# Attention kernel with fills: value products four rounds back, fill products in pairs in the array's row halves, another VectorE order

**Profiler page.** How to read it: one execution, slowest core, us unless ns; L and a number is a source line. 1 busy time by engine, 2 the same in 40 slices (tenths; PEclk the granted TensorE clock), 3 DMA queues, 4 the chain that set the end, 5 groups by cost and what they waited for, 6 DMA issues and landing times.

```text
span 436.7 us, 7394 instructions
## 1 busy us (share of the span) xinstructions
PE 409.7 (94%) x2544; PEld 219.2 (50%) x2544; DVE 285.2 (65%) x634; ACT 295.2 (68%) x341; POOL 107.2 (25%) x115
## 2 busy tenths in 40 slices
PE   8987989999999999999999999999999999999894
PEld 7874634345544455455444554445545445453363
DVE  7645467355974778667876688577875656547455
ACT  3524377868786687768776778768777778688711
POOL 7274204200321023400450034202350043003201
PEclk9886889999999999999999999999999999999999
DMA  5399127943599229923796239922892089602021
GB/s 156 117 138 129 23 99 109 132 58 96 82 128 135 75 65 134 156 68 96 124 133 138 96 71 132 182 56 77 136 147 89 36 113 137 139 2 97 2 98 48
DMA packets 29325, 44.18 MB, mean 101 GB/s; under 512 B 3880, under 2 KB 15144, under 8 KB 29256
## 3 DMA queue, kind: packets, MB, share of 16 engines
q1 hardware_dynamic: 27040, 38.31, 51.9%
q0 software_dynamic: 1040, 3.70, 2.7%
q10 hardware_dynamic: 1200, 1.59, 2.4%
HBM read 14.17 MB, written 4.25 MB: 42 GB/s over the span
## 4 chain that ended last, share of the span: by engine, by line
PE 80%; DVE 5%; DMA 5%; issue 4%; ACT 3%; SPq 2%; ACTq 0%; DVEq 0%
PE o_acc L1073 27%; PE scores L1059 19%; PE work L1101 10%; PE work L1124 9%; PE work L1184 6%; PE work L1112 3%; ACT probs L540 3%; DMA k_stack<-parts 2%; DMA y_q<-in_L_cond_k_weight_dram 1%; PE work L1227 1%; PE work L1034 1%; SPq L275 1%; SPq L282 1%; DMA x_res<-in_L_cond_u_weight_dram 1%; PE work L1199 1%
## 5 line engine op out<-in xcount | busy, mean ns | idle before, releaser
L540 ACT ACTIVATE probs<-scores 128x1024 f32<-128x1024 f32 x256 | 247.5, 1024 | 88.3 <-PE scores L1059 88.3
L1073 PE MATMUL o_acc<-probs,v_aug 128*32 128x512 f32 x1024 | 124.2, 603 | 0.0
L1059 PE MATMUL scores<-q_stack,k_stack 50*128 50x512 f32 x512 | 97.7, 454 | 14.2 <-SPq L284 7.1
L1059 PEld LDWEIGHTS scores<-q_stack,k_stack 50*128 50x128 f32 x512 | 40.1, 186 | 88.5 <-ACT probs L540 63.7
L1073 PEld LDWEIGHTS o_acc<-probs,v_aug 128*32 128x32 f32 x1024 | 26.8, 109 | 59.6 <-issue 57.2
L1124 PE MATMUL work<-vs_w,x_t 128*128 128x512 f32 x192 | 53.6, 424 | 0.0
L421 POOL TENSOR_TENSOR squares<-parts 128x512 bf16<-128x512 f32 x30 | 31.2, 1041 | 72.6 <-ACT parts L524 72.6
L379 POOL TENSOR_TENSOR rstd<-var_eps,half 128x4 f32<-128x4 f32 x8 | 8.3, 1039 | 147.8 <-DVE var_eps L633 145.4
L1124 PEld LDWEIGHTS work<-vs_w,x_t 128*128 128x128 f32 x192 | 36.4, 199 | 13.5 <-issue 6.1
L1101 PE MATMUL work<-x_t,qk_w 128*128 128x512 f32 x168 | 43.0, 404 | 0.0
L429 POOL TENSOR_TENSOR res<-res,x_res 128x512 f32<-128x512 f32 x15 | 19.1, 1279 | 78.5 <-DVEq L820 78.5
(11 more groups left out here) (161 smaller groups left out, 454.4 us busy)
## 6 DMA issues: line engine op xcount, KB each, us to landing
q_stack<-parts SPq DMA_DIRECT2D x96, 128.0 KB, 6.2
k_stack<-parts SPq DMA_DIRECT2D x88, 128.0 KB, 8.1
x_res<-in_x_dram SPq DMA_DIRECT2D x8, 512.0 KB, 5.6
x_sb<-in_x_dram SPq DMA_DIRECT2D x7, 512.0 KB, 5.0
out_dram<-res POOLq DMA_DIRECT2D x7, 512.0 KB, 10.3
rows<-rows_dram SPq DMA_DIRECT2D x7, 384.0 KB, 4.0
rows<-in_cond_dram SPq DMA_DIRECT2D x8, 128.0 KB, 4.9
k_stack<-parts ACTq DMA_DIRECT2D x8, 128.0 KB, 9.4
```

The lines of the kernel that those rows point to most:

```text
L540: nc.scalar.activation(probs[:, r % RING, pair:pair + 2, :], scores[:, pair:pair + 2, :], ACT.Exp).then_inc(exp_done, 1)
L1059: last = nc.tensor.matmul(scores[:, 2 * (u % 2) + e, :], k_stack[top:top + ROWS, t % 2, head, kt * P:(kt + 1) * P], q_stack[top:top + ROWS ...
L1073: last = nc.tensor.matmul(o_acc[DV * j:DV * (j + 1), :], v_aug[:, kt, 4 * g + j, :], probs[:, r % RING, 2 * (j % 2) + j // 2, :], start=(k ...
```

**Starting point.**

| what | value |
|---|---|
| time, median of 3 runs | 437.66 us (436.49 to 441.76) |
| span of the profiled execution | 436.7 us |
| PE busy | 409.7 us (94%) |
| PEld (weight loads, overlapping PE) | 219.2 us (50%) |
| ACT busy | 295.2 us (68%) |
| DVE busy | 285.2 us (65%) |
| POOL busy | 107.2 us (25%) |
| chain that ended last | PE 80%, DVE 5%, DMA 5%, issue 4%, ACT 3% |

**Task.**

```python
def cond_ref(x, q_weight, k_weight, v_weight, w_weight, u_weight, styles, num_heads):
    # B, S, H = 8, 512, 256; 16 heads of d = 16
    s1, s2 = styles[:, :H], styles[:, H:]
    x = x * s1[:, None, :]
    x = (x - mean(x)) * rsqrt(var(x) + 1e-5)
    # dcoef(w, s) = rsqrt(sum over i of w^2 s^2 + 1e-8)
    q = heads(einsum('bsh,oh->bso', x, q_weight) * dcoef(q_weight, s1))
    k = heads(einsum('bsh,oh->bso', x, k_weight) * dcoef(k_weight, s1))
    skip = einsum('bsh,oh->bso', x, v_weight) * dcoef(v_weight, s1) * s2
    v = heads(skip)
    attn = softmax(einsum('bhqd,bhkd->bhqk', q, k) * d ** -0.5)
    out = merge(einsum('bhqk,bhkd->bhqd', attn, v))
    out = einsum('bsh,oh->bso', out, w_weight) * dcoef(w_weight, s2)
    skip = einsum('bsh,oh->bso', skip, u_weight) * dcoef(u_weight, s2)
    return out + skip

def ffn_ref(lhs, rhs):          # rows of lhs and columns of rhs in 127 steps
    q_lhs, lhs_scale = int8_by_absmax(lhs, axis=2)
    q_rhs, rhs_scale = int8_by_absmax(rhs, axis=0)
    return dot(q_lhs, q_rhs, int32) * lhs_scale * rhs_scale

out = x + ffn_ref(cond_ref(x, ..., cond, 16), rhs)
```

**Modification.** Each superround now opens with the value products of four rounds back (LAG), and `probs` is a ring of four rounds. Behind them come what is left of the fills with all 128 rows (right-hand side, quantised transposes, int8 product, norms), then the two units of the first round, and then a pair of fill products with the units of the second round between its parts. The two products of a pair run at once, one on rows 0 to 63 and the other on rows 64 to 127 of the contraction, and then the other way round (`in_row_halves`); the second half waits until the first half of both is summed. The transposes of x are done in the same manner. All four value products of a batch now lie in its own first two superrounds, fold takes two banks, and the work of `step_fills`, VectorE and ScalarE's saves is put in the order that goes with it. Some small buffers are laid over others (row_max, norm_row, first_batch, shift, rhs_t) to make room for the ring. Of the diff, lines taken out are mostly left out here; they stand in the kernel above.

```diff
 def step_fills(t, last):
     a, z, y = t + 1, t - 1, t - 2
+    def both(kind, b):
+        return [(kind, b, 0), (kind, b, 1)]
+    values = [("v", t, 0), ("v", t, 1)], [("v", t, 2), ("v", t, 3)]
     if t == 0:
...
+        return [both("row", 0) + values[0], values[1], both("xt", a), [("q", a, 0), ("k", a, 0)],
+                [("q", a, 1), ("k", a, 1)], [("rhs", 0, 0)], [("norms", a, 0)], both("fold", a)]
     if t == last:
...
+        return [values[0], values[1], both("yqt", y), both("y", z), both("ffn", y), [], both("yqt", z),
+                both("ffn", z) + both("y", t)]
+    return [values[0], values[1], (both("yqt", y) if y >= 0 else [("rhs", 0, 1)]) + both("xt", a),
+            (both("ffn", y) if y >= 0 else [("rhs", 0, 2)]) + [("q", a, 0), ("k", a, 0)],
+            [("q", a, 1), ("k", a, 1)], both("y", z), [("norms", a, 0)],
+            both("fold", a)]
...
-    RING = 3
+    RING = 4
+    LAG = 4
...
+                    if i in (3, 7):
+                        save_values(2 * t + i // 4)
                     exponentials(t * ROUNDS + 2 * i)
-                    if i in (2, 6):
-                        save_first(2 * t + i // 4)
+                    if i in (3, 7):
+                        save_sums()
                     exponentials(t * ROUNDS + 2 * i + 1)
...
             def skip_matrix(a):
-                bank = ready("fold", a, 0).rearrange("p (c o) -> p c o", c=HC)
-                split(vs_w[:, 0, :, H:2 * H], vs_w[:, 1, :, H:2 * H], bank)
-                dve.sem_inc(work_freed, 1)
+                for c in range(HC):
+                    split(vs_w[:, 0, c, H:2 * H], vs_w[:, 1, c, H:2 * H], ready("fold", a, c)[:, 0:H])
+                    dve.sem_inc(work_freed, 1)
                 dve.sem_inc(fold_ready, 1)
...
                 if t == 0:
...
+                    modulate(1)
+                    measure()
+                v_and_skip(t, 0)
+                v_and_skip(t, 1)
+                if z >= 0:
+                    add_second(2 * z + 1)
+                    invert(2 * z + 1)
+                if t == 0:
                     normalise_x(1)
...
+                v_and_skip(t, 2)
+                v_and_skip(t, 3)
+                if t == 1:
+                    right_integers()
+                if y >= 0:
+                    integers(y, 0)
+                    integers(y, 1)
+                if z >= 0:
                     normalise(2 * z + 1)
...
                 if t == B - 1:
...
                     add_skip(z, 0)
+                    add_skip(z, 1)
+                    quantise(z, 0)
+                    quantise(z, 1)
                     product(y, 0)
                     product(y, 1)
...
                     add_second(2 * t)
                     invert(2 * t)
                     normalise(2 * t)
...
                     integers(z, 0)
                     integers(z, 1)
                     product(z, 0)
...
                 features(a, 0)
                 features(a, 1)
                 if y >= 0:
...
+                    product(y, 0)
+                    product(y, 1)
                 if a + 1 < B:
                     modulate(a + 1)
                     measure()
+                if t == 1:
+                    right_scales()
+                low_part(a, 0)
+                low_part(a, 1)
+                if a + 1 < B:
+                    normalise_x(a + 1)
+                low_part(a, 2)
+                low_part(a, 3)
+                if t == 0:
+                    right_features()
+                add_second(2 * t)
+                invert(2 * t)
+                largest_norms(a)
                 if z >= 0:
                     add_skip(z, 0)
...
+                    add_skip(z, 1)
+                normalise(2 * t)
+                bound_flag(a)
                 if z >= 0:
                     quantise(z, 0)
+                skip_matrix(a)
+                row_shift(a)
                 if t == 0:
...
+                    right_quantised()
                 if z >= 0:
                     quantise(z, 1)
...
             def scores_of(r):
+                unit_of_scores(2 * r)
+                unit_of_scores(2 * r + 1)
+            def unit_of_scores(u):
+                r = u // 2
...
             def values(b, k):
...
                 bank = claim("v", b, k)
...
+                def operands(rows_of):
+                    return [(bank, x_t[rows_of, i, c, k * P:(k + 1) * P], vs_w[rows_of, j, c, :])
                             for c in range(HC) for i, j in PART_PRODUCTS]
...
+                return operands
+            def projection(kind, a, g):
+                m = WQ if kind == "q" else WK
+                bank = claim(kind, a, g)
+                def operands(rows_of):
+                    return [(bank, qk_w[rows_of, i, m, c, g * P:(g + 1) * P], x_t[rows_of, j, c, :])
+                            for c in range(HC) for i, j in PART_PRODUCTS]
+                return operands
+            def fold_chunk(a, hc):
+                bank = claim("fold", a, hc)
+                def operands(rows_of):
+                    return [(bank[:, 0:H], wv_scaled[rows_of, c, hc * P:(hc + 1) * P], wu_t[rows_of, c, :])
+                            for c in range(HC)]
+                return operands
+            def output(z, i):
+                bank = claim("y", z, i)
+                def operands(rows_of):
+                    return [(bank[:, k * H:(k + 1) * H], o_n[rows_of, c, (2 * i + k) * P:(2 * i + k + 1) * P],
+                             w_demod[rows_of, z % 2, c, :]) for k in range(2) for c in range(HC)]
+                return operands
+            swaps = Tally()
+            def in_row_halves(pair, half, begin, end):
+                row_halves = (slice(0, HALF), slice(HALF, P))
+                first, second = pair[0](row_halves[half]), pair[1](row_halves[1 - half])
+                if half == 1 and begin == 0:
+                    swaps.count += 2
+                    pe.wait_ge(half_summed, swaps.count)
+                for n in range(begin, end):
+                    done = n == len(first) - 1
+                    for into, lhs, right in (first[n], second[n]):
+                        last = nc.tensor.matmul(into, lhs, right, start=(half == 0 and n == 0), stop=(half == 1 and done))
+                        if done:
+                            last.then_inc(work_ready if half else half_summed, 1)
+            def features_in_row_halves(a, half):
+                if half == 0:
+                    pe.wait_ge(xn_ready, a + 1)
+                    for c in range(HC):
+                        claim("xt", a, c)
+                else:
+                    swaps.count += 2
+                    pe.wait_ge(half_summed, swaps.count)
+                for k in range(KT):
+                    for c in range(HC):
+                        side = half ^ c
+                        rows_of = slice(side * HALF, (side + 1) * HALF)
+                        bank = work[:, USE[("xt", a, c)] % NW, :]
+                        last = nc.tensor.transpose(bank[:, k * P + side * HALF:k * P + (side + 1) * HALF],
+                                                   x_sb[rows_of, k, c * P:(c + 1) * P],
+                                                   ident[rows_of, side * HALF:(side + 1) * HALF])
+                        if k == KT - 1:
+                            last.then_inc(work_ready if half else half_summed, 1)
...
+            def ahead_of_values(t, i):
+                a = t + 1
+                if a < B:
+                    if i == 6:
+                        norms(a)
+                    if i == 7:
+                        norms_transposed(a)
+            def behind_values(t, i):
+                y = t - 2
+                if t == 0:
+                    if i == 5:
+                        right_features()
+                elif t == 1:
+                    if i == 2:
+                        right_integers()
+                    if i == 3:
+                        right_scales()
+                elif t == B - 1:
+                    if i in (2, 6):
+                        for n in range(2):
+                            quantised_transposed(y if i == 2 else t - 1, n)
+                    if i in (4, 7):
+                        for n in range(2):
+                            int_product(y if i == 4 else t - 1, n)
+                elif y >= 0:
+                    if i == 2:
+                        for n in range(2):
+                            quantised_transposed(y, n)
+                    if i == 3:
+                        for n in range(2):
+                            int_product(y, n)
+            def superround(t, i):
+                r = t * ROUNDS + 2 * i
+                a, z = t + 1, t - 1
+                ahead_of_values(t, i)
+                if r >= LAG:
+                    values_of(r - LAG)
+                    values_of(r - LAG + 1)
+                behind_values(t, i)
+                scores_of(r)
+                if i in (0, 1):
+                    if i == 0:
```

(128 more changed lines are left out.)

105 lines of the change are left out of this document (removed).

**After the run.** The kernel now needs 1.5% more time.

The changed kernel takes 444.07 us (442.48 to 447.45, four runs) where the kernel before took 437.34 beside it: 1.0149 times as long, 95% interval [1.0088, 1.0211]. It is slower; whether by as much as 2 per cent stays open. The profiled execution took 447.45 us with a span (first to last instruction) of 444.6; it is the slowest of the four, the others have spans of 440.4 to 441.5. In later jobs the kernel before lay at 440.4 to 442.5 us, so each kernel is given with its ratio to the kernel before in its own job.

A forecast was written before the change was run, and what follows sets the result against it. TensorE was taken as the bound. A batch falling from 49.6 to 45.4 us saves 34 us over eight; less 2 us at the end and about 6 in new waits, this gave 411 us, between 392 and 434.

The forecast's parts named there:

- The sum for a batch before: Eight superrounds of 6.2 us, 49.6 us: values 15.4, scores 10.8, 72 fill matmuls 19, other fills about 4.
- Fewer changes of the array: TensorE between values, scores and fills: switches saved; afterwards 32 score pairs at 0.235 us plus 1.6 us for eight switches.
- What a pair costs: Row-half fills on TensorE: 0.235 us a pair, from score matmuls, with part of each weight load's exposure expected saved.
- The end: End of the kernel: 2 us given back, as four rounds of values are left instead of two.
- The waits: About 6 us of new TensorE waits: ScalarE and VectorE nearly filled, a pair holding two of three work banks.
- My way to slower: VectorE frees banks late: 1 us at six pairs in eight batches, 48 us; about 454 us; over 2% slower 0.11.
- TensorE's own instructions: Fill matmuls on TensorE: doubled but run two at a time, so the array streams as long as before.

**Why the prediction was wrong.**

I had forecast 411 us; 444.07 were measured, outside my range of 392 to 434. **The main cause: the change saves only 0.8 us in a steady batch, not the 4.2 that I had summed. Against that stand a last batch 9.4 us longer (53.87 us against 44.47), 1.5 of it moved work, and pauses of TensorE that lengthen two other batches by about 5 us; the pauses come only where the added matmuls stand together with a slow path that TensorE jumps over.** (The slow path is for large scores: 68 matmuls in TensorE's instructions for every batch, behind the load of a flag and a branch, never run with these inputs.)

- *The sum for a batch before* is the step that failed first. I took eight superrounds (two rounds of attention each) of 6.2 us, 49.6 us, from one that holds a fill of twelve matmuls. Only three of the eight do. A whole batch, from scores to scores, took 47.59 us. In the terms of the sum, 72 fill matmuls at 19 us were too dear, for they took 17.6; 0.4 us of the 49.6 stood in no term; the values, 15.4 where they took 14.8, were too dear on both sides and cancel. So 1.9 of the 4.2 us, 15 us over eight batches, were never there to be saved.
- *Fewer changes of the array*, the saving that I expected, is real but small. I had 9.1 us for the scores of a batch with their changes, down from 10.8; they took 10.40, down from 10.74. That is another 1.3 us missing. With full-row fills in the places of the pairs each score unit (two matmuls) between fills cost 0.43 us instead of 0.25, and the kernel 474.5 us. So row halves pay for the score units put between the fills, and bring little beyond. The Trainium skill, "TensorEngine Tiling (Array Packing)", Tiling Modes, says that a change of tiling mode drains TensorE; these 0.43 and 0.25 us agree.
- *What a pair costs* was sized right as a sum: 72 fill pairs at 0.235 us, 16.9 us; measured 16.8. But my reason, that pairs hide part of a weight load, can hold at most for the products streamed in 256 columns (output and fold: 5.60 us to 4.79). Products of 512 columns took 12.00 us before and 12.03 after. The Trainium skill, "TensorE: Matmul & The Clock Gate", Part 3, says that a weight load overlaps running matmuls only where the rows of the array differ. These 512-column groups show no gain from it: twelve full-row matmuls took 3.00 us, twelve pairs 3.01.
- *The end* was set at 2 us, for two more rounds of values behind the last scores. The last batch cost 9.4, and not by these rounds: from its first scores on it holds 18 rounds of values in both kernels. Its fills now lie in few superrounds, and the others have nothing but values and scores while ScalarE needs 1.03 us for each exponential: 4.2 us more of waits for it, 2.8 us in two stretches with a granted clock near 0.56, 1.5 us of a value product that used to run in the batch ahead, and 1.4 us round a pause for which the profile names no releaser, less 0.65 us of a wait for VectorE that is gone. To put the values between the scores again there changed nothing (53.59 us). To put that batch back to the old order from its third superround on took 3.0 us off it, 4.1 where both kernels were without the slow path. The rest was not separated further by a run.
- *The waits* were to be for work banks, 6 us in all. In size that nearly came out, 0.7 us a steady batch more than before (1.95 against 1.26), but by luck: banks cost 0.4 us a batch, and 0.9 of the 1.95 were the load of the flag and the branch. My way to slower, VectorE freeing banks too late, for which I had 48 us, cost 1.7 in five batches.
- *TensorE's own instructions* stood at nothing in my sum: 592 more matmuls, each with a weight load, and in every batch the jump over the slow path. With fewer instructions and the jump there was no pause (the run with all 128 rows in every fill); with all the instructions and no jump there was none either (433.67 us). Only where both stand do the pauses come, of 1.74, 0.91 and 0.36 us in the trace of the changed kernel, with low clock behind the longest. The run without them took out the jump and the 68 matmuls jumped over at once, so which of the two counts was not separated. Taking the path out saved the changed kernel 10.4 us and the kernel before 3.2 by medians of different jobs, 11.0 and 4.3 by the spans of the traces; without it the two take 433.67 and 434.12 us, for the 1.1 us that the change then saves in a steady batch (46.95 us against 45.8) go again in the last one. That the instructions arrive late is inferred, from 29 transfers on the queue that brings them against 25, and from their times: each pause ends 1.5 to 1.6 us after such a transfer, the first for 20 to 21 us, and batches where the last transfer lay nearer have no pause. The Trainium skill, "Runtime: NRT & Kernel Launch", Instruction fetch mechanics, says that a taken branch out of the window already fetched stalls until its target has come. The 0.9 us a batch right behind the branch, between the last scores and the values, agree with that; the pauses come 3 to 7 us later.

**What to carry to other kernels.**

Take the time of a whole period from the trace before costing a change in one of its parts: one superround times eight was 2 us too long, more than the 0.8 us that the change then saved. Where a change packs filler work more densely, look at what is left for the stretches that lose it; the last batch, left bare, cost more than all steady ones gave. A wait that the profile gives to another engine, next to a branch, is tested by taking the branch out. A pause that it gives to nobody is worth setting beside the transfers of the queue that brings instructions.

**What the runs showed that was not expected.**

A path that never runs cost 10.4 us of 444.07 in one kernel and 3.2 of 437.34 in the other (medians of different jobs), and the profile named part of that as waits of each batch for an exponential (0.88 us) or for SyncE (1.07 us, of which 0.4 stay without the path). A few short waits behind one another can go with a fall of the clock: in superrounds with values and scores alone, where TensorE waited 0.9 and 0.4 us, the value products behind them in some cases ran at a granted clock of 0.52 to 0.57, about the lower level of 1.2 GHz, and took 3.2 to 3.5 us instead of 1.86. That befell one such superround of the last batch in one execution and three in another (the changed kernel without the slow path), while others with the same waits kept the full clock; what decides was not shown. So the last batches of single traces differ by some microseconds from this alone.
